# A graph layer on one core: 256 instead of 384 pairs of gathered rows staged through DRAM

## What was changed

`NPS`, the number of staged pairs, goes from 384 to 256, and with it the number of stages `NST` from 48 to 32. `FETCH_AT` has the same formula and so the same first 32 entries; the last one is 36. Nothing else is edited.

```diff
     RINGA = RING // 2
-    NPS = 384
+    NPS = 256
     NST = NPS // STAGE
```

## The computation

```python
x = h @ W                                  # 64 features
el, er = x @ Wl.T, x @ Wr.T                # 4 heads
e = exp(leaky_relu(el[src] + er[dst], 0.2))
w = e / segment_sum(e, src)[src]
heads = [segment_sum(w[:, hd:hd + 1] * x[dst], src) for hd in range(4)]
```

## Baseline

| | |
|---|---|
| runs | 3662.9 us median of 3 (3659.22 to 3675.61) |
| the profiled execution's own time | 3666.27 us |
| its span, first to last instruction | 3664.4 us |
| busy: PE, DVE, ACT, POOL | 1920, 2057, 1939, 1828 us |
| gathers L1698 | 1,612, from 222.7 us to 3052.6 us |
| groups of the sums (L883) | 299, from 708 us to 3123 us |

### Its profile

One profiled execution on the slowest core, in us unless ns is written; L12 is line 12 of the kernel. 1 busy time (PEld: TensorE's weight loads), 2 busy tenths in 40 slices (PEclk: granted clock), 3 DMA queues, 4 the chain that ended last, 5 costly groups with the idle time before them and its releaser, 6 DMA issues.

```text
span 3664.4 us, 48745 instructions
## 1 busy us (share of the span) xinstructions
PE 1920.1 (52%) x8560; PEld 1596.7 (44%) x8561; DVE 2056.5 (56%) x4632; ACT 1938.9 (53%) x6577; POOL 1828.4 (50%) x1826
## 2 busy tenths in 40 slices
PE   3732362056556565555535544545545547449884
PEld 1322131045545455454534444444444446447763
DVE  8981698455555555555534544544444447685344
ACT  2542141166666676665635655655555558466442
POOL 0047588734444343544346666666666662044434
PEclk8965575555555555555555555555555555559997
DMA  8012112212222212222111111111111110324555
GB/s 268 10 29 45 43 36 57 51 40 58 60 49 54 58 47 58 56 60 60 51 30 24 24 24 24 24 24 24 24 25 23 24 24 8 110 84 160 163 163 156
DMA packets 162143, 215.76 MB, mean 59 GB/s; under 512 B 47363, under 2 KB 117307, under 8 KB 161794
## 3 DMA queue, kind: packets, MB, share of 16 engines
q0 software_dynamic: 60992, 82.75, 11.5%
q1 hardware_dynamic: 93328, 123.63, 10.9%
q10 hardware_dynamic: 7730, 8.39, 0.8%
HBM read 128.60 MB, written 79.49 MB: 57 GB/s over the span
## 4 chain that ended last, share of the span: by engine, by line
issue 29%; DVE 25%; another core or an unknown queue 22%; PE 13%; DVEq 5%; ACT 5%; ACTq 1%; DMA 0%; POOL 0%; SPq 0%; POOLq 0%
DVE ps L875 6%; DVE big L899 4%; PE ps L1254 4%; DVE arena L710 4%; DVE arena L711 4%; PE ps L1347 2%; PE ps L1331 2%; DVEq L520 2%; PE ps L1213 1%; DVEq L899 1%; ACT arena L1521 1%; DVEq L897 1%; DVE arena L888 1%; PE ps L1339 1%
## 5 line engine op out<-in xcount | busy, mean ns | idle before, releaser
L1698 POOL DMA_INDIRECT arena<-gather_table,arena x1612 | 1628.2, 1010 | 1421.8 <-DMA staged_rows<-arena 508.6
L1254 PE MATMUL ps<-arena 128*128 x4784 | 1128.5, 419 | 805.9 <-issue 437.7
L1254 PEld LDWEIGHTS ps<-arena 128*128 128x128 f32 x4784 | 1058.7, 329 | 884.8 <-issue 883.0
L1521 ACT ACTIVATE arena<-lane,arena 128x32 f32<-128x32 f32 x2392 | 570.2, 313 | 428.7 <-issue 268.8
L899 DVE TENSOR_TENSOR big<-ps,big 128x65 f32 x1196 | 262.1, 219 | 821.1 <-remote 592.4
L875 DVE TENSOR_TENSOR ps<-ps,arena 128x512 f32<-128x512 f32 x598 | 387.9, 695 | 359.8 <-remote 225.9
L1499 ACT ACTIVATE arena<-ps 128x1024 f32<-128x1024 f32 x299 | 304.6, 1019 | 258.3 <-DVE ps L883 150.0
L1244 PE MATMUL ps<-el,pick_w 48*128 x1196 | 206.3, 294 | 359.9 <-issue 332.4
L883 DVE TENSOR_TENSOR ps<-ps,arena 128x1024 f32<-128x1024 f32 x299 | 366.3, 1225 | 15.0 <-remote 9.9
L888 DVE TENSOR_TENSOR arena<-ps,arena 128x1024 f32<-128x1024 f32 x299 | 363.6, 1216 | 5.9 <-ACT ps L1500 5.7
L1510 ACT ACTIVATE arena<-arena 128x2 f32 x1196 | 262.3, 286 | 166.3 <-issue 140.9
(11 more groups left out here) (292 smaller groups left out, 1903.6 us busy)
## 6 DMA issues: line engine op xcount, KB each, us to landing
staged_rows<-arena SPq DMA_DIRECT2D x48, 552.0 KB
arena<-staged_rows SPq DMA_DIRECT2D x48, 552.0 KB
arena<-gather_table,arena POOLq DMA_INDIRECT x1612
arena<-slot_rows SPq DMA_DIRECT2D x119, 128.0 KB
expert_rows<-arena SPq DMA_DIRECT2D x119, 128.0 KB
slot_rows<-ends_w SPq DMA_DIRECT2D x2, 4480.0 KB, 25.7
slot_rows<-ends_w SPq DMA_DIRECT2D x1, 6272.0 KB, 33.0
base<-in_x_dram SPq DMA_DIRECT2D x4, 1536.0 KB, 15.4
```

What stands on the lines that cost most here:

```text
L1254: ins = pe.matmul(ps[:, 6 + u % 2, i * AW:i * AW + AW], share_w[u % 4][:, (i * GT + c) * P:(i * GT + c + 1) * P], gat[:, bass.ds(place["ag ...
L1521: ins = act.activation(away[par][:, j, :], lane[:, 0:WN], ACT.Square, bias=loc[par][:, j:j + 1], scale=FAR)
L1698: pool.indirect_dma_start(rows, None, table_d, bass.IndirectOffsetOnAxis(ap=dst_x[:, t:t + 1], axis=0)).then_inc(s_gat[p % LAND], 16)
```

## Expected

The sums' loop was taken as bound by 18.9 us a turn plus a price per gather; stretches of -31.5, +6.2 and -21.1 us sum to -46.4, giving 3617 us against the median of 3662.9, range 3578 to 3658.

## On the chip

The kernel now needs 1.4% less time.

| | before | after |
|---|---|---|
| median of the runs | 3667.8 us (4 runs) | 3615.5 us (4 runs, 3613.4 to 3626.3) |
| ratio | | 0.9858, 95% interval [0.9838, 0.9879] |
| profiled execution | 3666.3 us, span 3664.4 | 3626.3 us, span 3624.4 |

The change makes the kernel 1.4% faster, 52 us; 3617 us was forecast. The profiled execution of after is the longest of its four runs, so its span shows 40 us of the gain.

What follows compares the result with a forecast made beforehand.

Steps and rivals of the forecast that it cites:

- Stretch 1: From 1223.4 us to fetch 31, 33 groups: 260.5 us becomes 229.0, a gain of 31.5, with the 64-gather burst at 73.1.
- the silence: POOL standing still between the burst of 64 gathers and fetch 31: some 100 us without a gather, turns of 18.9 us.
- Stretch 2: The rest of lot 0, 15 groups with 64 direct gathers: 108.1 us becomes 114.3, a loss of 6.2.
- Stretch 3: Lot 1, 180 groups with 972 gathers at 0.678 us: 1530.6 us becomes 1509.5, a gain of 21.1.
- what comes on top of 18.9 us goes by the gathers: Loop of sums: beyond 18.9 us a turn, each gather costs 0.82 us in the staged part, 0.678 in the direct part.
- The top of a turn crawls until POOL's burst of gathers has ended: Tops of turns, on ACT: with gathers under way, L1521 instructions each stand 1.07 to 1.09 us without a visible wait.
- The copies at nothing: SP's queue: the 16 spills and 16 fetches of 552 KB taken out were priced at about zero.
- Ahead of 1223 nothing changes: Before the group at 1223.4 us, nearest the fork, the preparation and earlier work were to keep their time.
- No change: Rival, 3663 us, chance 0.17: tops of turns cost by themselves, 75 turns remain, and where gathers fall is indifferent.
- the soft form: Softer no-change rival, same time: from 1223 to the end each gather costs a mean 0.749 us wherever it lands.
- The rule of the Trainium skill: Part of no change, chance 0.02: each turn pays an instruction fetch at its taken branch, in both kernels.
- Slower: Rival, 3715 us, chance 0.09: POOL's silence gives nothing back; turns from fetch 31 to 1891 become 4.15 us dearer, 49 us.

Runs made afterwards that it cites:

- spread: 256 staged pairs, with the burst of the first 32 direct pairs spread over the stretch where POOL stood still; ratio 0.9672 to the kernel before.
- half: 256 staged pairs, from pair 320 on only the first of a pair's two gathers made (486 fewer); ratio 0.8172 to the kernel before.
- three quarter: 256 staged pairs, from pair 320 on every second pair makes only its first gather (243 fewer); ratio 0.8959 to the kernel before.
- memsets: 256 staged pairs, with 200 small memsets on POOL where it stands still after the burst; ratio 0.9870 to the kernel before.

## Looking back

### Why the prediction was right, and where a step was off

**The three stretches.** Forecast 229.0, 114.3 and 1509.5 us, measured 231.8, 98.1 and 1513.1. The sum is 1843.0 in place of 1852.8, against 1899.2 before: 56 us gained where 46 were forecast.

*Stretch 1 held in its mechanism and in its size.* The burst came as 64 gathers, the turns of the silence at 19.0 us, and what is not turns is 231.8 - 155.9 = 75.9 us for the burst, 73.1 forecast. This is the point that decides against both rivals, which needed turns of more than 24.5 us there.

*Stretch 2 was mis-sized.* The term "64 gathers at 0.678, 43.4 us" measured 98.1 - 70.9 = 27.2 us for 60 gathers, 0.45 each. It took the price of lot 1, at 24 gathers a turn, to a stretch with 16 to 18.

*Stretch 3 held,* 1513.1 against 1509.5, since the price was used in the regime that it was read from. The direct turns of lot 1 take 34.8 us, 34.9 forecast:

```profile
1930.00:3000.00 1070.00, 150.63 (x123) 0.50 0.14 24
```

*The step that failed is "what comes on top of 18.9 us goes by the gathers",* with a price for each. The spread, half and three quarter kernels show a threshold in its place: some 12 gathers a turn are free, those above cost POOL's time. The forecast came out because it moved gathers between stretches whose mean prices had been measured, the burst's included, and not because the price is a constant. By prices read as means the spread was to gain 44 us at most, and it gained 69. That 3617 lies within 2 us of the median is luck on top: stretch 2 alone was 16 us off, the copies an estimated 9.

*"The top of a turn crawls until POOL's burst of gathers has ended"* has the place and the end wrong: in the burst the crawl falls far behind the top, and it ends some 10 us after the gathers ("What stays open").

*The copies at nothing* was off by an estimated 9 us, to the kernel's gain.

*"Ahead of 1223 nothing changes"* held for the code but not for this execution: its group that answers to 1223.4 comes at 1242.4, 19 us later. Up to the ninth group of the sums the kernels with 192 or more staged pairs have one order of work (one of them with its spills doubled), and in nine profiles this group starts anywhere from 773.7 to 794.6 us, before at 777.5 and after at 790.7. So 13 of the 19 us are there by then and lie within this scatter; what makes the scatter is not shown. The later start is also most of why the burst began at 1272 us and POOL restarted at 1484, where 1245 and 1450 were forecast. Behind the last group 539.0 us remain, 541.8 before. So -56.2 + 19.0 - 2.8 = -40.0 us is the difference of the spans.

**The rivals.** "No change" fell with the turns of the silence; in the soft form, one mean price wherever a gather lands, it fell with the spread kernel. The rule of the Trainium skill on a fetch of instructions at a taken branch that leaves the window ("Runtime: NRT & Kernel Launch", "Instruction fetch mechanics") would have given every turn its stall; the trace after has the same 18.9 us for a turn with no gather, and 18.9 us again with POOL busy in memsets. "Slower" fell with the same rows: the sums do use the silence.

**What stays open.** What holds the instructions back. Three things happen at a turn's top: the reading of places into registers, the jump, and the fetch of what stands behind it. But the crawl is not tied to the top. In the burst of the kernel after, PE is past the top of its turn at 1275.09 us, runs on at full speed for two groups and more, and crawls from 1289 us to the next top:

```profile
1275.09 0.76 PE L1244 MATMUL ps<-el,pick_w 48*128 x4 [0.95 <-issue]
...
1286.63 2.39 PE L1254 MATMUL ps<-arena 128*128 x10 [2.37 <-issue]
1290.88 0.27 PE L1254 MATMUL ps<-arena 128*128 x1 [1.86 <-issue]
...
1363.69 0.49 PE L1244 MATMUL ps<-el,pick_w 48*128 x3 [1.15 <-issue]
```

So it starts more than 10 us after the first gather (1272.45) and ends 10 us after the last one, which is done at 1353.8. And the memsets on POOL, which are written out one behind the other with no place to read and no jump between them, crawled too, once ten of them had run. So neither the reading of places nor the jump is needed for it. Whether the fetch of instructions is what waits, no run here shows.

### What to carry to other kernels

Where an engine feeds a loop that it is able to outrun on the mean, count its work per turn and not per kernel. In this kernel, work that came evenly hid below a knee, each piece above it cost about its full time, and a burst of 64 cost nearly as if nothing were hidden (75.9 us, with some 80 us of issuing). A buffer that lets a feeder run ahead is worth having only while the feeder runs evenly; here the stand-still of 130 us and the burst ahead of it were the costliest 64 gathers of the kernel, and two lines that spread them gave 69 us more, against the 52 of the change. And a price read as a mean from one stretch may be carried only to a stretch with the same load.

### What the runs showed of the hardware that was not expected

While indirect gathers are issued back to back (0.94 us busy, one each 1.25 us), instructions come about 1.40 us apart for long stretches on PE and ACT, and behind the gathers on POOL itself, where an undisturbed PE makes 16 matmuls in 3.67 us. After a burst of 64 it lasts about 10 us beyond the last gather (1343.7 to 1353.7 us with memsets, 1353.8 to 1363.7 without), with nothing on any DMA queue for the last 8 of them, so it is neither POOL's issuing alone nor the gathers' transfers. Eleven gathers a turn, spread, do almost none of it (19.7 us in place of 18.9), and memsets on POOL none.
